# Values 1 and 3 behind maxima 2-3 and 6-7 in a pipelined attention step

## The diff under test

In one step of TensorE's list two pieces of the values and one score tile change places. Nothing changes in other engines' lists, nor in what any piece computes or waits for.

```diff
                 each(q, 3, scores, 0)
                 each(q, 3, scores, 1)
+                each(q, 3, scores, 2)
                 each(q, 2, maxima, 6, 7)
-                each(q, 3, scores, 2)
+                each(q, 4, values, 3)
                 each(q, 2, masks, 6, 7)
-                each(q, 4, values, 3)
                 each(q, 3, scores, 3)
...
                 each(q, 3, scores, 7)
                 each(q, 4, transpose_y)
-                each(q, 3, values, 1)
                 each(q, 4, out_project)
                 each(q, 3, scores, 8)
                 each(q, 1, maxima, 2, 3)
+                each(q, 3, values, 1)
                 each(q, 3, scores, 9)
                 each(q, 1, masks, 2, 3)
```

## The program it belongs to

```python
Q, K, V = proj(Wq, bq), proj(Wk, bk), proj(Wv, bv)      # 16 heads of 8 features
Q, K = _apply_rope(Q, cos, sin), _apply_rope(K, cos, sin)
scores = jnp.einsum('bhqd,bhkd->bhqk', Q, K) / jnp.sqrt(8)
scores = jnp.where(causal, scores, -1e10)
att = jax.nn.softmax(scores, axis=-1)
y = jnp.einsum('bhqk,bhkd->bhqd', att, V)
x = _layernorm(x + y @ Wo.T + bo)
...                                                     # then a top-2 layer of 8 experts
```

## The kernel as it stood

| What | Value |
|---|---|
| time, median of 3 | 749.05 us |
| the profiled execution's own time / its span | 748.63 us / 746.9 us |
| busy: TensorE matmul, VectorE, ScalarE, GpSimd | 83%, 66%, 53%, 52% |
| share of TensorE in the chain that ended last | 56% |
| attention steps | slices 1 to 28 of 40 |
| transposes of x start in two neighbouring steps | 303.23 us and 316.46 us |
| maxima 6-7 start, score tile 2 behind them starts | 307.12 us, 307.66 us |
| the shift is ready (VectorE), its matmul starts (TensorE) | 312.77 us, 312.91 us |
| transposes of y start, output projection starts | 313.25 us, 314.35 us |

### Its profile

How to read it: one execution, slowest core, us unless ns; L and a number is a source line. 1 busy time by engine, 2 the same in 40 slices (tenths; PEclk the granted TensorE clock), 3 DMA queues, 4 the chain that set the end, 5 groups by cost and what they waited for, 6 DMA issues and landing times.

```text
span 746.9 us, 21394 instructions
## 1 busy us (share of the span) xinstructions
PE 620.4 (83%) x6860; PEld 408.6 (55%) x6860; DVE 495.1 (66%) x1349; ACT 397.8 (53%) x837; POOL 388.1 (52%) x685
## 2 busy tenths in 40 slices
PE   1186989999999999999999999866898779879800
PEld 0033555666666666666666665534676557657600
DVE  7265767887888888888888886316869944222241
ACT  0104656776777767677777776725464225453300
POOL 7003455656666566565666656522233577734434
PEclk9989999999999999999999999977999889989955
DMA  2334453342332323333233331001121035335330
GB/s 62 82 106 113 118 147 88 79 100 70 93 80 75 95 73 89 80 75 94 75 87 81 81 83 34 18 8 36 47 81 43 29 94 150 98 99 150 94 86 27
DMA packets 99093, 60.14 MB, mean 81 GB/s; under 512 B 20775, under 2 KB 89243, under 8 KB 99025
## 3 DMA queue, kind: packets, MB, share of 16 engines
q1 hardware_dynamic: 97000, 55.78, 28.8%
q0 software_dynamic: 2048, 3.80, 1.6%
HBM read 32.05 MB, written 27.71 MB: 80 GB/s over the span
## 4 chain that ended last, share of the span: by engine, by line
PE 56%; DVE 12%; SPq 9%; issue 8%; POOL 7%; DMA 4%; ACT 2%; DVEq 0%; POOLq 0%; ACTq 0%
PE bank L776 11%; PE bank L740 8%; PE bank L791 8%; SPq L561 4%; PE bank L795 3%; PE bank L987 3%; PE bank L973 3%; PE bank L821 3%; PE bank L836 2%; SPq L546 2%; PE bank L844 2%; PE bank L753 2%; DMA stacked_parts<-parts 2%; PE bank L808 2%; PE bank L722 2%
## 5 line engine op out<-in xcount | busy, mean ns | idle before, releaser
L1592 POOL TENSOR_SCALAR_AFFINE_SELECT probs<-probs 128x256 f32<-128x256 f32 (+1 forms) x384 | 190.6, 502 | 182.2 <-ACT probs L1021 171.8
L1021 ACT ACTIVATE probs<-bank 128x512 f32<-128x512 f32 x384 | 215.6, 597 | 59.3 <-PE bank L776 59.0
L1251 DVE TENSOR_REDUCE row_max<-bank 128x2 f32<-128x512 f32 (+8 forms) x384 | 192.6, 549 | 42.4 <-PE bank L753 40.3
L776 PE MATMUL bank<-q_ring,KM 128*128 128x256 bf16 (+1 forms) x1024 | 143.6, 249 | 13.8 <-DMA q_ring<-shift_out 8.5
L776 PEld LDWEIGHTS bank<-q_ring,KM 128*128 128x128 bf16 x1024 | 70.3, 98 | 74.7 <-issue 34.5
L740 PE MATMUL bank<-KM,q_ring 128*32 128x512 bf16 (+6 forms) x1536 | 96.4, 339 | 11.5 <-DMA KM<-stacked_parts 7.3
L791 PE MATMUL bank<-probs,V 128*32 128x256 f32 x1024 | 82.0, 394 | 1.9 <-POOL probs L1592 1.9
L844 PE MATMUL bank<-x1T_all,fw 128*128 (+1 forms) x128 | 65.8, 662 | 3.8 <-ACT KM L1034 3.5
L903 PEld LDWEIGHTS bank<-fw,KM 128*128 128x128 f32 x512 | 60.2, 194 | 6.7 <-issue 4.8
L903 PE MATMUL bank<-fw,KM 128*128 128x128 f32 x512 | 61.8, 279 | 1.4 <-ACT KM L1034 1.4
L1112 ACT ACTIVATE y_out<-resid,minus_mean,rstd 128x128 f32<-128x128 f32 x64 | 26.3, 483 | 64.3 <-POOL minus_mean L1639 64.2
(11 more groups left out here) (179 smaller groups left out, 997.1 us busy)
## 6 DMA issues: line engine op xcount, KB each, us to landing
stacked_parts<-parts SPq DMA_DIRECT2D x128, 64.0 KB, 2.1
KM<-stacked_parts SPq DMA_DIRECT2D x128, 48.0 KB
q_ring<-stacked_parts SPq DMA_DIRECT2D x96, 48.0 KB
x_in<-in_L_attn_x SPq DMA_DIRECT2D x32, 128.0 KB, 2.2
stacked_parts<-parts SPq DMA_DIRECT2D x32, 128.0 KB, 2.0
x_rows<-x SPq DMA_DIRECT2D x32, 128.0 KB, 1.8
x_in<-x_rows SPq DMA_DIRECT2D x16, 256.0 KB, 2.8
out<-y_out SPq DMA_DIRECT2D x16, 256.0 KB, 2.4
```

Of the source, the lines that this page charges most:

```text
L776: mm = pe.matmul(score_ps[i % 2][:, h * width:(h + 1) * width], KM[b.mod][:, first + h, j, kb * P:(kb + 1) * P], QS[b.mod][:, j, kb * P:T] ...
L1021: act.activation(probs[:, i, :], score_ps[i % 2][:, :], ACT.Exp, scale=SCALE).then_inc(p_sb, 1)
L1251: reduced = dve.tensor_reduce(row_max[:, s, g0:g0 + count], max_ring[u % 2][:, at:at + count * keys].rearrange("p (g k) -> p g k", k=keys) ...
L1592: pool.affine_select(out=diag, in_=diag, pattern=[[0, heads], [1, P]], compare_op=ALU.is_ge, fill=0.0, base=0, channel_multiplier=-1).then ...
```

## Timing with the edit

New time over old: 1.0426, so slower.

The kernel became slower: 781.64 us (median of 6 runs, 780.06 to 783.04) against 749.02 us (6 runs, 747.03 to 750.32), a ratio of 1.0426 with a 95% interval of 1.0408 to 1.0444. The profiled execution took 780.49 us, its span is 778.7 us. The forecast was 785 us, range 763 to 802, and slower with a chance of 0.88. All times here are of fast runs; one run at a granted clock of 0.66 (921.01 us, of the kernel with VectorE's subtraction moved) is left out.

A forecast was written before the change was run, and what follows sets the result against it. TensorE was taken as the bound, with little room beside it; 1.1 + 0.5 - 0.2 = 1.4 us a step over some 31 steps gave 792 us, lowered for a shorter subtraction to 785 us, range 763 to 802.

The forecast's parts named there:

- Score tile 2 would wait about 0.5 us for ScalarE: At score tile 2, due at 307.12: TensorE idles about 0.5 us until ScalarE's exp of tile 0 at about 307.6.
- VectorE's reduction of maxima 6-7 would start about 1.2 us later: On VectorE, behind the later masks: the reduction begins at about 309.3, not at 308.14, 1.2 us later.
- So the shift's matmul, and TensorE behind it, would come 1.1 us later, with the 0.5 us inside: VectorE has little idle time up to the shift, so its matmul comes about 1.1 us later, tile 2's wait included.
- The output projection would wait about 0.5 us for the copy of y: At the output projection: ScalarE's copy of y, 0.37 us, loses its cover by values 1; TensorE waits about 0.5 us.
- Values beside maxima would give 0.2 us back in the second place: At values 1 behind maxima 2-3: less switching, maxima from 0.54 to about 0.39 us, 0.2 us given back in all.
- 31 full steps: Over the whole kernel: the loss of 1.4 us a step counts for some 31 full steps, 43 us.
- the 792 us of the sum: Whole kernel: 1.1 + 0.5 - 0.2 = 1.4 us a step, 43 us in all, gives 792 us.
- the 0.2 us taken off: VectorE's subtraction, 0.86 us beside a GpSimd select, may run shorter when moved, taking some 0.2 us a step off.
- The way to the other side: VectorE's chain is slack, late work meets both waits; packing saves 0.4 us a step, 737 us; chance of faster 0.07.

## Afterwards

### Why the prediction was right in direction and size, and where it missed

Times within a step are counted from score tile 0, the first tile of the second computing of the scores. Tile i may be written once ScalarE has taken the exp of tile i-2, and the shift is what VectorE makes of the row maxima.

Main cause of the outcome: TensorE is as busy as before (620 us) and idles longer. The change puts two pieces of TensorE's list directly behind what they depend on (score tile 2 behind the exp of tile 0, the output projection behind ScalarE's copy of y), takes away the work that covered those waits, and puts the masks that VectorE needs behind 0.8 us of values. Alone, the first place (score tile 2 ahead of maxima 6-7, values 3 ahead of masks 6-7) took the kernel from 749.0 to 773.75 us and the second (values 1 behind maxima 2-3) to 759.25 us; together it is 781.64 us. By steps the two cost 0.81 and 0.39 us, together 1.21 us of a step that took 13.34.

- **Score tile 2 would wait about 0.5 us for ScalarE.** Right. The trace after has an idle 0.47 us there in each step, and with this tile alone moved the kernel took 762.65 us, 0.42 us a step more. Tile 2 starts 1.07 us behind tile 0 in both kernels.
- **VectorE's reduction of maxima 6-7 would start about 1.2 us later.** Right: 2.80 us behind score tile 0, before 1.55 us, which is 1.25 us.
- **So the shift's matmul, and TensorE behind it, would come 1.1 us later, with the 0.5 us inside.** Mechanism borne out, size missed: 0.80 us (the shift's matmul starts 7.12 us behind tile 0, before 6.32). This is the step that failed. It took VectorE's way from the reduction to the shift to be as long as before, and it shrank by 0.44 us, from 4.63 to 4.19. In the step that was read, the subtraction for the second part had taken 0.86 us beside a select of GpSimd and now took 0.42. The prediction saw this and allowed 0.2 us; in that step it is all of 0.44. In every second step of the kernel before the subtraction is short (0.41 us), and then the second operation of the shift is the long one (0.61 us, after 0.19): the way to the shift had one such collision in each step, and the later start escapes both. (In one step of four the subtraction took 0.69 us.) The Trainium skill, on the page "SBUF — State Buffer", section "SBUF: two separate sides", says that a VectorE operation with two SBUF inputs and a GpSimd operation that reads SBUF hold a shared port pair by turns for a whole instruction. The lengths of 0.86 beside 0.42 us and 0.67 beside 0.19 us agree with it.
- **Where it is paid.** The prediction named the shift's matmul only. TensorE is late before that: score tile 4 already starts 0.78 us later against tile 0 than before. About half of it (0.38 us) is there at score tile 3; the rest comes around maxima 8-9, whose second unit waits for the reduction of unit 7 (23 times between 100 and 440 us after, not among the waits listed in that stretch before). Behind that, score tile 5 waits for exp 3, since on ScalarE exp 3 is queued behind a conversion that needs VectorE's subtraction. With values 3 alone ahead of the masks nothing idles before tile 2, and the kernel still took 757.86 us, by these two waits. With the first place changed and the subtraction pulled ahead of the reduction, tile 5 came 0.20 us earlier, the shift ran into a select instead (0.67 us for 0.19), and the step stayed at 14.18 us against 14.15. So VectorE's late chain meets TensorE at three points, and freeing one gave nothing while the next held.
- **The output projection would wait about 0.5 us for the copy of y.** The wait is there, 0.46 us idle in each step, and its price was set too low: with only the projection moved ahead of values 1 the kernel took 764.93 us and a step is 0.64 us longer.
- **Values beside maxima would give 0.2 us back in the second place.** About right: 0.25 us, the difference between that kernel (13.98 us a step) and the one with only the second place changed, values 1 behind maxima 2-3 (13.73). Maxima 2-3 cost 0.39 us to the next start when values follow (331.98 to 332.37 after), and 0.50 us when a score tile follows (315.21 to 315.71 before). The prediction took 0.54 us for this from maxima 6-7; there the tile that follows starts by the exp, and with masks behind them the same maxima took 0.50 us. Net, the second place cost 0.39 us a step, where 0.3 were forecast.
- **31 full steps.** Too many: 32.6 us at 1.21 us a step are 27 steps. The steps that fill the pipeline lose little: between the transposes of O of the first and the fourth sequence the kernel after falls back by 0.95 us in three steps, and over the next 24 steps by 29.5 us. 27 steps in place of 31, and 1.21 in place of 1.4 us, together turn the 792 us of the sum into the measured 782. With the 0.2 us taken off, the forecast stood at 1.2 us a step, and that it meets the 1.21 is partly luck: the first place was then put at 0.9 us and cost 0.81, the second at 0.3 and cost 0.39.

The way to the other side, that both waits are met by work that is late already, did not come about: before the change TensorE idled less than 6 us between 100 and 440 us by its listed waits, so little was late.

How the first place's 0.81 us come out of its two halves, which alone cost 0.42 (score tile 2) and 0.31 us (values 3), can be read from the timelines in two parts. Up to the transposes of O TensorE is later against tile 0 by 0.60 us with the tile alone, by 0.17 with the values alone and by 0.78 with both: here the halves add up. From there to the shift's matmul it takes 2.21 us where VectorE's chain is in time, as with the tile alone. Before, the mean of four steps is 2.38 us, since the collisions with GpSimd hold TensorE up; with the values alone it is 2.52, with both 2.43. So the kernel before already lost 0.17 us a step there. The tile alone wins that back (0.60 - 0.17 = 0.43), the values alone make it worse (0.17 + 0.14 = 0.31), and both together leave it nearly as it was (0.78 + 0.05 = 0.83). These sums meet the measured 0.42, 0.31 and 0.81 within 0.02 us.

What stays open is what the first place would cost if VectorE's chain were in time at all its points; no run here frees them all.

### What to carry to other kernels

In a list that one engine runs in order, a piece is worth as much for the wait that it covers as for its own packing: before moving one, look up what the next piece waits for and when that will be ready. Here 0.25 us of packing was bought with 0.64 us of uncovered waiting. Ask also which engine is fed by a piece that goes back in the list, and follow that engine's work to every place where it comes back, not only to the nearest one. Read the lengths of its operations in more than one step, since an operation that is long there because of its neighbour may be short at its new place.

### What the runs showed of the hardware

- A two-input operation of VectorE on SBUF takes longer when it falls into a select of GpSimd, and the profile shows it as a long operation, not as a wait: 0.86 for 0.42 us (128x256), 0.67 for 0.19 us (128x32). What counts is when the select ends. In the kernel before, the select of 309.23 ended at 309.87 and the subtraction 0.27 us behind it; the select of 310.85, in the kernel with the subtraction moved, ended at 311.49 and the shift's operation 0.04 us behind it. The same distances, within 0.02 us, stand at the other collisions with a select from 200 to 350 us in the kernel before and in that kernel. It also goes the other way: a copy of GpSimd (128x256) that began during the subtraction of 0.86 us took 0.59 us, and 0.40 in the step after the change. In the step that was read, moving off the collision returned 0.44 us of the 1.25 us by which the reduction started later.
- Going from matmuls of 32 columns side by side to full-width ones and back costs TensorE time though no wait is listed: 0.25 us a step for one pair of such changes. The Trainium skill, on the page "TensorEngine Tiling (Array Packing)", section "Key Properties", says that a change of the tiling mode drains the engine. The 0.50 us for 0.39 us of maxima 2-3 agrees with it; that the drain is the reason was not tested apart.
- TensorE's granted clock was 1.00 (2.4 GHz) from 200 to 480 us both before and after, and 0.94 and 0.91 in the stretch from 20 to 100 us. The longer step is seen at the full clock, so the clock has no part in it.
